# Recurrence result kept in SBUF, an MLP split of 24 and 8 column blocks, and down projections spread between the units

## What was changed

- The recurrence result stays in SBUF for all 16 tiles; its store to DRAM and its loads are gone.
- Stages 1 and 2 do 24 inner blocks in groups of 8, 4, 3, 3, 3 and 3; stage 3 does 8, in 2 segments of 4.
- A group's down units stand between MLP units. The right half of a down result is added to the sum by VectorE; the left half still goes through an identity matmul.
- Six MLP units run between the transposes of stage 1.
- Gate/up weights have 5 buffers and later 4, where they had 6; the first four are loaded ahead of the k, v, r weights.
- The pace of the casts goes by matmuls done, not by units. Buffers are laid out anew.

```diff
-GP = 5
-NGRP = 4
+GROUPS = (8, 4, 3, 3, 3, 3)
+NGRP = len(GROUPS)
+FIRST = [sum(GROUPS[:g]) for g in range(NGRP + 1)]
+NICA = FIRST[-1]
-NGU = 6
+NGU = 5
...
-    d_rw = nc.dram_tensor("rw_scr", [NT, 128, KC * 128], BF16, kind="Internal").ap()
...
+    rw_all = b16(A_RW, NT * 1024).rearrange("p (t m n) -> p t m n", t=NT, m=KC)
...
-    order = []
+    order = [("mlp", ic, b) for ic, b in ((0, 0), (1, 0), (0, 1), (1, 1), (0, 2), (0, 3))]
+    NPRE = len(order)
...
     for grp in range(NGRP):
-        order += [("mlp", GP * grp + c, b) for c in range(GP) for b in range(NB)]
-        order += [("down", grp, t) for t in range(NT)]
+        ic0, ic1 = FIRST[grp], FIRST[grp + 1]
+        if grp == 0:
+            order += mlps(1, 2, 3)
+        for ic in range(ic0 + (1 if grp else 2), ic1 - 1):
+            order += mlps(ic, 0, 1, 2, 3)
+        order += mlps(ic1 - 1, 0, 1) + downs(grp, 0, 4) + mlps(ic1 - 1, 2, 3) + downs(grp, 4, 9)
+        if grp + 1 < NGRP:
+            order += mlps(ic1, 0, 1) + downs(grp, 9, 14) + mlps(ic1, 2) + downs(grp, 14, 16) + mlps(ic1, 3)
+        else:
+            order += downs(grp, 9, 16)
...
+    cost = [0]
+    for what, i, j in order:
+        cost.append(cost[-1] + (16 if what == "mlp" else 2 * GROUPS[i] + (i > 0)))
...
     def units(u):
-        return range(9 * u // 2, 9 * (u + 1) // 2)
+        return range(step_at[u], step_at[u + 1])
+
+    def pieces_by(end):
+        if end <= NPRE:
+            return NTAB + 2
+        return min(NCH, NTAB + 2 + NCH * (cost[end] - cost[NPRE]) // (cost[NUN] - cost[NPRE]))
+
+    def gu_buf(c):
+        return c % NGU if c < 2 * FIRST[2] else (c - 4) % 4
...
+        for c in range(4):
+            load_gu(c)
         for m in range(KC):
...
-        for ic in range(NGU // 2, NICA):
...
+        for c in range(NGU, 2 * NICA):
+            p = gu_last[c]
...
+            end = at["mlp", p // 2, NB - 1] + 1
+            while n < pieces_by(end):
                 cast_tab(n)
                 n += 1
-            e.wait_ge(pe_u, end)
-            load_gu(2 * ic)
-            load_gu(2 * ic + 1)
+            e.wait_ge(pe_u if p % 2 else pe_g, end)
+            load_gu(c)
...
         for t in range(NT):
             transposes(t)
             if t == 13:
                 k_unit(0)
+            if t >= 5 and t % 2:
+                b = order[(t - 5) // 2][2]
+                e.wait_ge(ac_xfm, 4 * b + 4)
+                mlp_unit((t - 5) // 2)
...
             mlp_unit(ns[0])
             if m == 0:
                 q_units(b)
+            for n in ns[1:1 + third]:
+                mlp_unit(n)
             if m % 2 == 0:
                 sims(4 * b + m // 2)
-            mlp_unit(ns[1])
             if u + 2 < NU:
                 k_unit(u + 2)
-            mlp_unit(ns[2])
+            for n in ns[1 + third:1 + 2 * third]:
+                mlp_unit(n)
             if u + 1 < NU:
                 v_unit(u + 1)
-            for n in ns[3:]:
+            for n in ns[1 + 2 * third:]:
                 mlp_unit(n)
...
             if what == "down":
-                e.tensor_copy(out=ya[j][:, 512:1024], in_=ps_u[n % 2]).then_inc(dv_h1, 1)
+                if i:
+                    e.tensor_tensor(out=ya[j][:, 512:1024], in0=ya[j][:, 512:1024], in1=ps_u[n % 2],
+                                    op=ALU.add).then_inc(dv_h1, 1)
+                else:
+                    e.tensor_copy(out=ya[j][:, 512:1024], in_=ps_u[n % 2]).then_inc(dv_h1, 1)
                 return
...
+            grp = grp_of(i)
+            if grp and i == FIRST[grp]:
+                e.wait_ge(pe_u, at["down", grp - 1, 4 * j + 3] + 1)
+            elif grp:
+                e.wait_ge(pe_u, at["down", grp - 1, NT - 1] + 1)
...
-            if u >= 4 and u % 2 == 0:
-                e.wait_ge(st_rw[u // 2 % 2], 16 * (u // 4))
-            e.activation(out=sr[u // 2 % 2][:, :, u % 2, :], in_=ps_x[0].rearrange("p (t n) -> p t n", t=4),
+            b, m = u // KC, u % KC
+            if m == 0 and b >= 2:
+                e.wait_ge(pe_u, at["down", 2 * b - 3, NT - 1] + 1)
+            e.activation(out=rw_all[:, 4 * b:4 * b + 4, m, :], in_=ps_x[0].rearrange("p (t n) -> p t n", t=4),
                          func=AF.Sigmoid).then_inc(ac_sr, 1)
...
```

More of the change, by code:

```diff
@@ L30 @@
 NG = 32
-GP = 5
-NGRP = 4
-NICA = GP * NGRP
+GROUPS = (8, 4, 3, 3, 3, 3)
+NGRP = len(GROUPS)
+FIRST = [sum(GROUPS[:g]) for g in range(NGRP + 1)]
+NICA = FIRST[-1]
 NICB = NIC - NICA
 NSEG = NICB // 4
-NGU = 6
+NGU = 5
 A_YA = 0
-A_HA = A_YA + NT * 2048
-A_WDA = A_HA + NB * 4 * GP * 256
-A_WK = A_WDA + GP * 2048
+A_RW = A_YA + NT * 2048
+A_WK = A_RW + NT * 2048
 A_WV = A_WK + 16384
@@ L47 @@
 A_XN = A_WQ + 8192
-A_GU = A_XN + KC * XS * 2
-A_ZB = A_GU + NGU * 2048
+A_ZB = A_XN + KC * XS * 2
 A_Z2 = A_ZB + 2 * 2 * 516 * 4
-A_SR = A_Z2 + 2 * 2048
-A_Q = A_SR + 2 * 2048
+A_Q = A_Z2 + 2 * 2048
 A_TK = A_Q + 4096
 A_KEYS = A_TK + 4096
[L55 to L60, removed]
-B_PD = A_WK + 9 * 4096
[L62 to L66, removed]
+A_GU = A_KEYS + 2048
+A_X = A_GU + 4 * 2048
+A_END = A_X + 5 * 2048
+H_AT = [None, [A_RW + 24576, A_RW + 28672, A_RW + 16384, A_RW + 20480]]
+H_AT += [[A_RW + 24576, A_RW + 28672, A_X]] * 2 + [[A_X, A_WQ, A_WQ + 4096]] * 2
+W_AT = [[A_X + (1 + c) * 2048 for c in range(4)] + [A_RW + 16384 + c * 2048 for c in range(4)],
+        [A_X + (1 + c) * 2048 for c in range(4)]] + [[A_X + (2 + c) * 2048 for c in range(3)]] * 4
+B_SLOT = [A_WK + i * 4096 for i in range(9)] + [A_MIX + 12288 + i * 4096 for i in range(3)] + [A_ZB]
+B_PD = A_WK + 9 * 4096
+B_XNL = B_PD + 4096
+B_XF = B_XNL + 2048
 B_HM = B_XF + 2048
 B_HT = B_HM + NSEG * 1024
-B_DG = B_HT + NSEG * 1024
-B_XT = A_WQ
+B_XT = [A_MIX, A_MIX + 4096, A_WQ, A_WQ + 4096]
+B_OT = A_MIX + 8192
 B_GU = A_XN
[L72 to L75, removed]
+B_WO = [A_ZB + 4096 + c * 2048 for c in range(4)] + [A_Q + c * 2048 for c in range(4)]
+B_DG = A_Q + 8192
+B_WD = A_GU
+assert B_HT + NSEG * 1024 <= A_MIX and B_GU + 2 * NSEG * 8192 <= A_ZB
+assert B_WO[3] + 2048 <= A_Q and B_DG + 1024 <= A_GU and B_WD + NICB * 2048 <= A_END
 def ts(i, n=128):
@@ L132, in build @@
     wfin = alloc("wfin", [128, 32], F32)
-    arena = alloc("arena", [128, (A_END + 4096) // 4], F32)
+    arena = alloc("arena", [128, A_END // 4], F32)
     ar_b = arena.ap().bitcast(BF16)
@@ L144, in u32 @@
         return ar_u[:, off // 4:off // 4 + n]
-    xin = [f32(A_YA + i * 4096, 1024) for i in range(4)] + [f32(A_MIX + 8192 + i * 4096, 1024) for i in range(4)]
+    xin = [f32(A_RW + 16384 + i * 4096, 1024) for i in range(4)] + [f32(A_MIX + 8192 + i * 4096, 1024) for i in range(4)]
     x_at = (0, 1, 2, 3, 4, 5, 6, 7, 0, 1, 2, 3, 6, 7, 0, 1)
@@ L156, in build @@
     den = [zbuf[i][:, 0, 0:512] for i in range(2)]
-    sr = [b16(A_SR + i * 2048, 1024).rearrange("p (t a n) -> p t a n", t=4, a=2) for i in range(2)]
+    rw_all = b16(A_RW, NT * 1024).rearrange("p (t m n) -> p t m n", t=NT, m=KC)
+    rw_t = [b16(A_RW + t * 2048, 1024) for t in range(NT)]
     gu_w = [b16(A_GU + i * 2048, 1024) for i in range(NGU)]
-    h_a = [b16(A_HA + b * GP * 1024, 4 * GP * 128).rearrange("p (t c n) -> p t c n", t=4, c=GP)
-           for b in range(NB)]
-    wda = [b16(A_WDA + i * 2048, 1024) for i in range(GP)]
+    h_ya = b16(A_YA, NT * 1024).rearrange("p (t c n) -> p t c n", t=NT, c=8)
+    wda = [[b16(o, 1024) for o in W_AT[g]] for g in range(NGRP)]
     ya = [b16(A_YA + t * 2048, 1024) for t in range(NT)]
-    xnt = [b16(A_YA + 16384 + i * 2048, 1024) for i in range(2)]
+    xnt = [b16(A_X + 2048 + i * 2048, 1024) for i in range(2)]
     q_b = [b16(A_Q + j * 1024, 512) for j in range(4)]
@@ L179, in build @@
     wd_ic = [b16(B_WD + i * 2048, 1024) for i in range(NICB)]
-    wo_c = [b16(B_WO + i * 2048, 1024) for i in range(KC)]
+    wo_c = [b16(o, 1024) for o in B_WO]
     xnl = b16(B_XNL, 1024)
-    rwt = [b16(B_RWT + i * 2048, 1024) for i in range(2)]
     xf = b16(B_XF, 1024)
@@ L185, in build @@
     ht = [b16(B_HT + i * 1024, 512) for i in range(NSEG)]
-    xt = [f32(B_XT + i * 4096, 1024) for i in range(2)] + [f32(B_XT2 + i * 4096, 1024) for i in range(2)]
+    xt = [f32(o, 1024) for o in B_XT]
     ot = f32(B_OT, 1024)
@@ L189, in build @@
     diag = [b16(B_DG + i * 256, 128) for i in range(4)]
[L191 removed]
+    gu_late = [b16(B_GU + i * 8192, 4096).rearrange("p (j k n) -> p j k n", j=4, k=KC)
                for i in range(2 * NSEG)]
@@ L222, in build @@
     ld_gu = [sem("ld_gu%d" % i) for i in range(NGU)]
-    ld_wda = [sem("ld_wda%d" % i) for i in range(GP)]
-    st_rw = [sem("st_rw%d" % i) for i in range(2)]
+    ld_wda = [sem("ld_wda%d" % i) for i in range(8)]
     gath = [sem("gath%d" % i) for i in range(NSLOT)]
@@ L228, in build @@
     ld_wo = sem("ld_wo")
-    ld_rw = [sem("ld_rw%d" % i) for i in range(2)]
     ld_xt = [sem("ld_xt%d" % i) for i in range(4)]
@@ L255, in n_prod, with mlps, downs @@
         return n // 2
-    order = []
-    for grp in range(NGRP):
```

(129 more changed lines are left out.)

32 lines of the change are left out of this document (3 added, 29 removed).

## The computation

```python
xn = layernorm(x)                                   # 2048 x 1024 per core
k, v, r = mix(xn, shift(xn)) @ Wk.T, Wv.T, Wr.T     # three mixes, 1024 x 1024 weights
rwkv = sigmoid(r) * wkv(w, u, k, v)                 # recurrence over time, per channel
s = rwkv @ Wo.T
q = xn @ Wq.T                                       # 4 heads, two halves of 64
... # top 8 of 128 keys per half, top 8 of the 64 sums -> indices, scores
w = silu(xn . down_embed[indices]) * softmax(scores)    # 32 rows per token, table of 16384
experts = sum(w * up_embed[indices])
mlp = (silu(xn @ Wg.T) * (xn @ Wu.T)) @ Wd.T        # inner size 4096 = 32 blocks of 128
out = x + s * silu(mlp + experts)
```

## The kernel as it stood

| | us |
|---|---|
| median of 3 runs | 1783.81 (1780.33 to 1913.94) |
| the profiled execution's own time | 1793.8 |
| its span (slowest core) | 1792.0 (other cores 1772.3 and up) |
| TensorE busy | 1346.3 (75%) |
| VectorE busy | 1255.1 (70%) |
| ScalarE busy | 853.4 (48%) |
| GpSimd busy | 825.1 (46%) |

### Profiler output for the unedited kernel

One profiled execution on the slowest core, in us unless ns is written; L12 is line 12 of the kernel. 1 busy time (PEld: TensorE's weight loads), 2 busy tenths in 40 slices (PEclk: granted clock), 3 DMA queues, 4 the chain that ended last, 5 costly groups with the idle time before them and its releaser, 6 DMA issues.

```text
span 1792.0 us, 24697 instructions; the slowest of 8 cores (1772.3 to 1792.0 us)
## 1 busy us (share of the span) xinstructions
PE 1346.3 (75%) x5952; PEld 562.6 (31%) x5952; DVE 1255.1 (70%) x2891; ACT 853.4 (48%) x1717; POOL 825.1 (46%) x908
## 2 busy tenths in 40 slices
PE   1699879987999699980546777777777677776767
PEld 1344334432444244330212222222223232322322
DVE  6756785678667866770437777777777777877767
ACT  3634553455444644430325555455555554555545
POOL 3212122222222222224556667667776666676764
PEclk9999989998999999995768989988898898999889
DMA  9999999999999999999999999999999999999996
GB/s 231 178 118 123 124 108 124 124 121 112 124 123 123 114 132 119 115 111 184 260 261 320 325 329 317 325 323 319 321 325 319 319 330 324 316 323 324 319 319 227
DMA packets 147851, 405.62 MB, mean 226 GB/s; under 512 B 15872, under 2 KB 24064, under 8 KB 147712
## 3 DMA queue, kind: packets, MB, share of 16 engines
q0 software_dynamic: 129760, 370.47, 93.6%
q1 hardware_dynamic: 9360, 29.36, 4.9%
q10 hardware_dynamic: 8592, 4.22, 1.2%
HBM read 493.38 MB, written 79.69 MB: 320 GB/s over the span
## 4 chain that ended last, share of the span: by engine, by line
DMA 57%; issue 16%; PE 10%; DVE 6%; POOL 5%; ACT 4%; another core or an unknown queue 1%; DVEq 0%; ACTq 0%; POOLq 0%
DMA tabb<-upE 22%; DMA arena<-tabb,expi 18%; DMA tabb<-downE 17%; ACT arena L1167 3%; PE ps_b L574 3%; DVE arena L976 3%; POOL arena L421 2%; PE ps_a L640 2%; PE ps_b L585 2%; PE ps_d L640 2%; DVE arena L983 1%; DVE arena L927 1%; ACT wfin L1172 1%; POOL arena L388 1%
## 5 line engine op out<-in xcount | busy, mean ns | idle before, releaser
L421 POOL DMA_INDIRECT arena<-tabb,expi x512 | 617.9, 1207 | 304.4 <-issue 143.8
L976 DVE SCALAR_TENSOR_TENSOR arena<-arena 128x1024 bf16<-128x1024 bf16 x256 | 313.0, 1223 | 135.4 <-DMA arena<-tabb,expi 108.2
L1167 ACT ACTIVATE arena<-arena 128x1024 bf16<-128x1024 bf16 x256 | 270.4, 1056 | 234.8 <-DVE arena L983 182.4
L640 PE MATMUL ps_a<-arena 128*128 128x512 bf16 x512 | 169.6, 419 | 194.4 <-DVE arena L927 173.4
L640 PE MATMUL ps_d<-arena 128*128 128x512 bf16 x512 | 169.1, 420 | 116.5 <-DVE arena L927 89.5
L927 DVE TENSOR_SCALAR arena<-c_identb,wfin,probs 128x128 bf16<-128x128 bf16 x512 | 168.6, 329 | 76.1 <-ACT wfin L1172 55.7
L983 DVE TENSOR_TENSOR arena<-arena 128x1024 bf16<-128x1024 bf16 x256 | 175.9, 687 | 47.1 <-DMA arena<-tabb,expi 41.5
L343 POOL DMA_DIRECT2D tabb<-upE x128 | 66.3, 518 | 304.3 <-DMA tabb<-upE 292.6
L343 POOL DMA_DIRECT2D tabb<-downE x128 | 66.3, 518 | 265.4 <-DMA tabb<-downE 252.5
L1172 ACT ACTIVATE wfin<-dots 128x1 f32<-128x1 f32 x512 | 100.8, 202 | 160.9 <-DVE arena L976 91.1
L445 PE MATMUL ps_b<-arena 128*128 128x512 bf16 x640 | 151.8, 379 | 10.6 <-DVE arena L870 9.9
(11 more groups left out here) (130 smaller groups left out, 2054.0 us busy)
## 6 DMA issues: line engine op xcount, KB each, us to landing
tabb<-downE POOLq DMA_DIRECT2D x128, 256.0 KB, 16.3
tabb<-upE POOLq DMA_DIRECT2D x128, 256.0 KB, 16.3
arena<-x_nat SPq DMA_DIRECT2D x32, 512.0 KB, 12.4
arena<-wgS POOLq DMA_DIRECT2D x32, 256.0 KB, 16.3
arena<-wuS POOLq DMA_DIRECT2D x32, 256.0 KB, 17.4
arena<-wdT POOLq DMA_DIRECT2D x32, 256.0 KB, 18.5
arena<-tabb,expi POOLq DMA_INDIRECT x512
out_nat<-arena SPq DMA_DIRECT2D x15, 512.0 KB
```

The costliest lines, as they stand in the source:

```text
L421: e.indirect_dma_start(out=gslot[n % NSLOT], out_offset=None, in_=d_tabb, in_offset=IndirectOffsetOnAxis(ap=expi[:, n:n + 1], axis=0)).the ...
L640: mm = e.matmul(ps_e[w % 2][:, ts(n, 512)], diag[g % 4], gslot[slot][:, 1024 + n * 512:1536 + n * 512], start=(g == 0), stop=(g == NG - 1))
L976: e.scalar_tensor_tensor(out=gslot[slot][:, 0:1024], in0=gslot[slot][:, 0:1024], scalar=1.0, in1=xnl, op0=ALU.mult, op1=ALU.mult, accum_ou ...
L1167: e.activation(out=pdot[q % 2], in_=pdot[q % 2], func=AF.Copy, accum_out=dots[:, g:g + 1]).then_inc(ac_dots, 1)
```

## A guess before measuring

The prediction took TensorE to set the first part's end (30 us later) and full DMA to bound the second (26 and 13 us less): -9 us, so about 1775 us, 8 in 10 between 1735 and 1815.

## Measured

The kernel now needs 4.5% more time.

The changed kernel takes 1859.05 us (median of 4 runs, 1856.61 to 1870.49) against 1782.54 us for the kernel before in the same comparison: ratio 1.0446, 95% interval 1.0391 to 1.0502, so it is slower. The profiled execution took 1860.27 us, its span is 1858.7 us. Times of executions in which one die was held at a lower clock are left out of the comparisons, and so are the cores of that die where a trace has one; of the run with the down units in a row this leaves one time of five.

What follows compares the result with a forecast made beforehand.

Steps and rivals of the forecast that it cites:

- first part: Up to the end of the table casts, about 805 us: net 30 us longer, ending near 835 us.
- second part: The gathers after the casts, 987 us: 26 us less for twelve fewer weight pieces, 13 us less for the dropped read-back.
- spreading the down units gives back about 28 us over the three weak stretches: First part: down units no longer 16 in a row lift stretches with TensorE 83 us busy per 100 toward 94.
- The matmuls were priced too low: TensorE's early work: 368 more matmuls at 0.212 us each; 272 of them, beyond the first 100 us, cost 58 us.
- The six units in the first stage: First 100 us, TensorE only 45 us busy: six MLP units, 96 matmuls, go in there and are left out of the added 58 us.
- The casts were rightly put behind TensorE: First part: DMA work would come to 812 us, inside TensorE's 835 us, so TensorE sets the end.
- The way to slower that the forecast named: Fewer gate/up buffers, loads queued behind casts: TensorE waits some 3 us at each of 20 blocks, 1835 us; slower had 0.14.

Runs made afterwards that it cites:

- three groups of eight: Changed kernel with its 24 early blocks in three groups of 8, later groups sharing result and down-weight buffers, steps cut evenly: ratio 1.0036 to the kernel before.
- six groups put back: Kernel with three groups of eight, given the changed kernel's 8, 4, 3, 3, 3, 3 again, shared buffers and even steps kept: 1871.45 and 1877.77 us, 1.044.

## Looking back

### Why the prediction was wrong

The forecast was 1775 us, no change to speak of: a first part (up to the end of the table casts, 805 us before) 30 us longer, a second part 39 us shorter. Measured were 105.5 us longer and 38.8 us shorter.

**The main cause** of the slower kernel is the division of the early MLP into six groups, mostly of three blocks. It makes 96 down units, 80 of them of 7 or 9 matmuls, where the kernel before had 64 of 10 or 12. With the groups alone set to three of eight, in a kernel otherwise the same, the time went from 1.044 to 1.004 of the kernel before, the end of the first part from 920 to 822 us, and TensorE's idle time from 101 us to its last unit from 121 to 63 us; its waits before down units fell from 74 to 9 us. How the groups do this is read from the traces: TensorE can be only two units ahead of VectorE, VectorE evicts none while it does a step's recurrence, and short units fill that time badly.

**The step that failed** is "spreading the down units gives back about 28 us over the three weak stretches". It took the weak stretches for an effect of where the down units stood, and priced the more numerous and smaller ones by their matmuls alone, with no waiting. With the down units put back in a row the one time was 1878.47 us, no different from the changed kernel's 1872 to 1886 on a chip as slow. With the 20 us that six MLP units were to fill in the first stage, the forecast had TensorE's idle time up to its last unit fall by 48 us; it grew by 33, from 129 us (807 less 678 busy) to 162 (939 less 777). From 101 us on it grew by 43 us, and the waits before down units by 39 (41 to 80 us). Over the kernels that leave VectorE's recurrence and its order of work as they are, idle time is smaller where the mean unit is longer (matmuls of all units over their number; the stretch from 101 us to TensorE's last unit):

| kernel | units | matmuls a unit | idle us |
|---|---|---|---|
| before, 320 matmuls added | 144 | 16.2 | 61 |
| three groups of eight | 144 | 16.2 | 63 |
| before | 144 | 14.0 | 74 |
| changed; run again; down units in a row; six groups put back | 192 | 12.4 | 117; 120; 122; 121 |
| changed, four blocks left out | 176 | 11.4 | 147 |
| changed, 384 matmuls taken out | 192 | 10.4 | 152 |

The table is not a proof of the mechanism: idle time also grows when matmuls are taken out and anything but TensorE sets the pace, and of the last row's 35 us over the changed kernel 13 are waits for weights. Three groups against six changes the length and the number of units together, so how much is due to shorter units and how much to 48 more evictions is not shown. That VectorE's recurrence is a part of the other side was shown by a run with seven eighths of it left out: TensorE's last unit ended at 905 us instead of 949 on the same chip. But some 80 to 94 us of idle time stayed, and moving two evictions of each step ahead of parts of the recurrence gained nothing that can be told (1.037 of the kernel before, where the changed kernel is at 1.032 and 1.045). What sets the rest is open.

**The matmuls were priced too low.** 368 more at 0.212 us are 78 us; TensorE's busy time to its last unit went from 678 to 777 us, 99. The price was read from a stretch with the granted clock at 1.00. From 101 us to the last unit the mean clock was 0.97 before, 0.94 in the changed kernel, 0.93 with the six groups put back and 0.97 with three; in the first 101 us it fell from 0.98 to 0.88. In the kernel before with 320 matmuls added, at 0.97, they cost 72 us, 0.225 each. So the lower clock is the likely reason for the other 20 us; no run took it apart.
**The six units in the first stage** filled only 10.5 us of idle time there (46.0 to 56.5 us busy in 101 us), half of the 20 the forecast gave them: by 101 us 32 more matmuls were done, not 96. And in this arrangement matmuls cannot be taken away at their price: 384 fewer brought the last unit only from 939 or 949 to 918 us.

**The casts were rightly put behind TensorE:** the chain of waits of the first part was 97% casts before and goes mostly by TensorE after, with the DMA share down from 1.02 to 0.88. **The second part came out right** in its sum, to a microsecond; that it is made of 26 us of weight pieces and 13 us of read-back was not taken apart by a run, so the fit may be luck.

**The way to slower that the forecast named,** weights coming late to TensorE with fewer buffers, 60 us in all, is not what happened: TensorE waited 6.5 us for them from 101 us on.

What stays open, beside the above: with three groups the kernel is level with the one before, not faster. That run loads ten down-weight pieces less than a true kernel with three groups would, and its first part ends with the casts, so the true one would probably be somewhat later. Whether SBUF has room for it was not tried.

### What to carry to other kernels

Before units of work are made smaller or interleaved differently, look for what the engine that frees their buffers does between evictions, and whether the units in flight fill that time. In one step of the changed kernel an MLP unit of 3.6 us and a down unit of 1.7 us stood against 14 us in which VectorE evicted nothing (5.4 us of mixing and 8.7 us of recurrence), and TensorE stood still for 9.24 us of them. How long units must be was not measured. Work that moves from a stage bound by DMA to one bound by TensorE costs its matmuls and the waits it uncovers; price the second by the idle time that stands before such units in the trace of before, per unit, and not at zero. Here 41 us before 64 down units would have made 61 us for 96, an estimate from the trace of before; 80 were measured.

### What was not expected of the hardware

Adding 320 matmuls to the kernel before moved TensorE's last unit by 62 us (807 to 869) and the time by only about 35 us (1.96% of 1815). The gathers wait for the casts and the late weight loads: in the kernel before the first one started at 833 us, 26 us behind TensorE's last unit, and with the matmuls added at 874 us, 5 us behind it, so they moved by 41 us only. And the same kernel differs from chip to chip by more than many changes do: the kernel before took 1780 us on one chip and 1811 to 1823 us on another.
